# A vision-transformer block on one core: tile 0 behind four chunks, V's upper passes first, K in front of the sums, rounding on ACT

## What was changed

Embedding: four chunks go first for all tiles in place of three; ACT and DVE split the last chunk in two steps each. Tile 0 is normalised by DVE straight from PSUM; V's weights are split in another order, and PE makes V's upper passes of both halves of tile 0 first. V takes other banks. The sums of magnitudes, the gate and the signs of the feed-forward weights come later. Pairs: K comes ahead of the softmax sums on DVE; six passes of projection 2 stand ahead of the scores of pair 1; ACT rounds the projection weights of pairs 2 to 7 in place of GpSimd; the lower output weights are subtracted in other steps. Feed-forward: four buffers for ReLU in place of three, and some steps in another order.

```diff
...
-EARLY = 3
+EARLY = 4
...
-RELUS = 3
-TOGETHER = (1, PAIRS - 1)
-TILE_AFTER = {1: 2, 4: 3, 5: 4}
-COPY_AFTER = {1: 2, 3: 3, 4: 4}
+RELUS = 4
+TILE_AFTER = {1: 2, 4: 3, 6: 4}
+COPY_AFTER = {1: 2, 3: 3, 5: 4}
...
         S_BANK, T_BANK, Z_BANK, J_BANK = B[0:2], B[2:4], B[4:6], B[6:8]
-        V_BANK = [(B[5], B[2], B[3], B[4])[n % 4] for n in range(2 * NT)]
-        TOTAL = B[0][:, 40:42]
+        V_BANK = [B[n] for n in (5, 0, 1, 2, 3, 4, 5, 2, 3, 4)]
+        TOTAL = B[5][:, 0:2]
         XT_BANK = [B[6:8], [B[3], B[5]]]
...
-            def values_weights_lo(half, k):
+            def values_weights_lo(half):
                 c = slice(half * 512, half * 512 + 512)
-                pool.wait_ge(wvh_done, k + 1)
-                pool.tensor_tensor(wv_lo[:, k, c], wv_sb[:, k, c], wv_hi[:, k, c].bitcast(F32),
+                pool.wait_ge(wvh_done, 1)
+                pool.tensor_tensor(wv_lo[:, 0, c], wv_sb[:, 0, c], wv_hi[:, 0, c].bitcast(F32),
                                    ALU.subtract).then_inc(wv_late, 1)
...
+            values_weights_lo(0)
             inverse_root(0, rs0)
             inverse_root(1, rs0)
-            values_weights_lo(1, 0)
-            inverse_root(2, rs0)
-            values_weights_lo(1, 1)
-            inverse_root(3, rs0)
-            inverse_root(4, rs0)
+            values_weights_lo(1)
+            for i in range(2, NT):
+                inverse_root(i, rs0)
...
                 src = wqk_sb[:, j * KD * 256:(j + 1) * KD * 256]
-                if j >= 2:
-                    pool.wait_ge(proj_done, 4 * (j - 1))
-                pool.tensor_copy(wqk_hi[par][:, :], src).then_inc(wqh_done, 1)
-                pool.wait_ge(wqh_done, j + 1)
+                if j < 2:
+                    pool.tensor_copy(wqk_hi[par][:, :], src).then_inc(wqh_done, 1)
+                    pool.wait_ge(wqh_done, j + 1)
+                else:
+                    pool.wait_ge(wqh_late, j - 1)
                 pool.tensor_tensor(wqk_lo[par][:, :], src, wqk_hi[par][:, :].bitcast(F32),
...
-            pool.wait_ge(shift_ready, NT)
             pool.wait_ge(ld_wqk01, 16)
...
                 pool.wait_ge(h_ready, i + 1)
-                pool.wait_ge(xn_done, i + 1)
+                if i:
+                    pool.wait_ge(xn_done, i)
+                else:
+                    pool.wait_ge(xn_first, 1)
                 pool.tensor_tensor(h0[0:n, i, :], h0[0:n, i, :], rows[0:n, 0:DIM], ALU.add).then_inc(hb0_ready, 1)
...
             for j in range(PAIRS):
+                if j < 2:
+                    split_pair(j + 2, j % 2)
                 for h in range(2):
                     differences(j, h)
-                if j < PAIRS - 2:
-                    if j == 0:
-                        pool.wait_ge(ld_wqk, 16)
+                if 2 <= j < PAIRS - 2:
                     split_pair(j + 2, j % 2)
+                if j == 6:
+                    out_weights_lo(3)
                 for h in range(2):
                     divided(j, h)
-                if 2 <= j < 6:
-                    out_weights_lo(j - 2)
+                if j in (2, 4, 5):
+                    out_weights_lo((2, 4, 5).index(j))
...
                 n = TILES[t][1]
-                act.wait_ge(shift_ready, i + 1)
+                act.wait_ge(shift_ready, i)
                 act.wait_ge(h_ready, i + 1)
...
             inputs_hi(0, PIECE, XWC)
-            for k in range(1, KP):
+            for k in range(1, KP - 1):
                 inputs_hi(k, 0, XWC)
+            inputs_hi(KP - 1, 0, PIECE)
+            inputs_hi(KP - 1, PIECE, XWC)
             act.wait_ge(ld_small, 16)
...
             act.activation(first[0:FIRST, :], first_sb[:, :], ACT.Copy).then_inc(fh_done, 1)
-            for k in range(KD):
+            def values_weights_hi(k):
                 act.wait_ge(ld_wv[k], 16)
                 act.activation(wv_hi[:, k, :], wv_sb[:, k, :], ACT.Copy).then_inc(wvh_done, 1)
+
+            values_weights_hi(0)
             embedded(0)
+            values_weights_hi(1)
             embedded(1)
-            normalised0(0)
             transposed_hi(act, 0)
-            embedded(2)
             normalised0(1)
             transposed_hi(act, 1)
+            embedded(2)
+            values_out(0)
+            values_out(1)
+            normalised0(2)
             embedded(3)
-            normalised0(2)
-            values_out(0)
+            transposed_hi(act, 2)
             embedded(4)
-            transposed_hi(act, 2)
+            values_out(2)
             normalised0(3)
-            values_out(1)
             normalised0(4)
-            values_out(2)
             transposed_hi(act, 3)
...
                 act.wait_ge(proj_done, 4 * j + c + 1)
+                if (j, c) == (2, 0):
+                    act.wait_ge(s_done, 4)
                 act.activation(QT[:, c * HALF:(c + 1) * HALF], J_BANK[c][:, 0:HALF], ACT.Identity,
...
                                scale=SCALE).then_inc(exp_done, 1)
+
+            def pair_hi(j):
+
+                act.wait_ge(ld_wqk, 16)
+                act.wait_ge(proj_done, 4 * (j - 1))
+                act.activation(wqk_hi[j % 2][:, :], wqk_sb[:, j * KD * 256:(j + 1) * KD * 256],
+                               ACT.Copy).then_inc(wqh_late, 1)
...
                 values_out(at)
+                if at == 6:
+                    pair_hi(2)
                 if at == 7:
...
                         attended_hi(j - 2, part)
+                if 1 <= j < PAIRS - 2:
+                    pair_hi(j + 2)
                 for c in range(2):
...
                 for h in range(2):
-                    if j >= 1 and not (j in TOGETHER and h):
+                    if j >= 1:
                         transposed(j - 1, h)
-                    if j in TOGETHER and not h:
-                        transposed(j - 1, 1)
+                for h in range(2):
                     if 1 <= j < PAIRS:
...
                               ALU.subtract).then_inc(first_ready, 1)
-            inputs_lo(KP - 1, KP + 1, PIECE, XWC)
-
-            def values_weights_lo(half, k):
+            inputs_lo(KP - 1, KP + 2, PIECE, XWC)
+
+            def values_weights_lo(half):
                 c = slice(half * 512, half * 512 + 512)
-                dve.wait_ge(wvh_done, k + 1)
-                dve.tensor_tensor(wv_lo[:, k, c], wv_sb[:, k, c], wv_hi[:, k, c].bitcast(F32),
+                dve.wait_ge(wvh_done, 2)
+                dve.tensor_tensor(wv_lo[:, 1, c], wv_sb[:, 1, c], wv_hi[:, 1, c].bitcast(F32),
                                   ALU.subtract).then_inc(wv_ready, 1)
...
                 dve.wait_ge(rstd_ready, i + 1)
-                if i < NT:
+                if i == 0:
+                    dve.wait_ge(h_ready, 1)
+                    dve.tensor_scalar(xn[0:n, t, :], B[0][0:n, 0:DIM], mv[0:n, t, 0:1], w,
+                                      ALU.subtract, ALU.mult).then_inc(xn_first, 1)
+                elif i < NT:
                     dve.tensor_scalar(shift[0:n, t:t + 1], mv[0:n, t, 0:1], w, -1.0,
...
             together(variance0(0))
-            values_weights_lo(0, 0)
             together(variance0(1), refine0(0))
-            values_weights_lo(0, 1)
+            together(refine0(1))
+            transposed_lo(0)
+            values_weights_lo(0)
             together(variance0(2))
-            transposed_lo(0)
-            together(refine0(1))
-            together(refine0(2), variance0(3))
+            values_weights_lo(1)
             transposed_lo(1)
-            together(variance0(4), refine0(3))
+            together(variance0(3), refine0(2))
+            together(variance0(4))
+            transposed_lo(2)
+            together(refine0(3))
             together(refine0(4))
-            transposed_lo(2)
-            sum_of_magnitudes(0)
             transposed_lo(3)
             transposed_lo(4)
+            sum_of_magnitudes(0)
             for h in range(2):
-                dve.wait_ge(h_ready, h + 1)
+                dve.wait_ge(v_ready, h + 2)
                 dve.memset(S_BANK[h][:, :], 0.0).then_inc(zeros_ready, 1)
-            sum_of_magnitudes(1)
...
             keys(0, 1)
-            dve.wait_ge(total_done, 1)
-            dve.tensor_scalar(gate[:, 0:2], TOTAL, 1.0 / (DIM * FF), EPS,
-                              ALU.mult, ALU.add).then_inc(gam_done, 1)
-            dve.wait_ge(gam_done, 1)
-            dve.tensor_scalar(gate[:, 2:4], gate[:, 0:2], -0.5, None, ALU.mult).then_inc(gate_done, 1)
-            dve.wait_ge(gate_done, 1)
-            dve.tensor_scalar(gate[:, 0:2], gate[:, 0:2], 0.5, None, ALU.mult).then_inc(gate_ready, 1)
-            dve.wait_ge(gate_ready, 1)
+            sum_of_magnitudes(1)
+
+            def gates():
+                dve.wait_ge(total_done, 1)
+                dve.tensor_scalar(gate[:, 0:2], TOTAL, 1.0 / (DIM * FF), EPS,
+                                  ALU.mult, ALU.add).then_inc(gam_done, 1)
+                dve.wait_ge(gam_done, 1)
```

(105 more changed lines are left out.)

## The program it belongs to

```python
h = concat([cls, patches @ W.T + b]) + pos_embed          # 16 images x 37 tokens, 768 -> 256
h = h + attention(layernorm(h))                           # 16 heads of 64, causal, softmax
h = h + ffn(layernorm(h))

def attention(x):
    q, k, v = x @ W_Q + b_Q, x @ W_K + b_K, x @ W_V + b_V  # per head
    s = where(tril, q @ k.T / 8, -100000.)                # within an image of 37 tokens
    return sum over heads of W_O @ (softmax(s) @ v) + b_O

def quantize(W):
    return clip(round(W / (mean(abs(W)) + 1e-5)), -1, 1)
def ffn(x):                                               # 256 -> 1024 -> 256
    return relu(x @ quantize(W1).T + b1) @ quantize(W2).T + b2
```

## The kernel as it stood

| | before |
|---|---|
| time of the profiled execution | 122.2 us |
| its span | 120.2 us |
| PE busy | 114.8 us (95%) |
| PE weight load busy | 106.2 us (88%) |
| DVE busy | 85.8 us (71%) |
| GpSimd (POOL) busy | 68.6 us (57%) |
| ACT busy | 64.0 us (53%) |
| share of PE in the chain that ended last | 86% |
| granted PE clock, mean | 0.999 |

### One profiled run, no edit

One profiled execution on the slowest core, in us unless ns is written; L12 is line 12 of the kernel. 1 busy time (PEld: TensorE's weight loads), 2 busy tenths in 40 slices (PEclk: granted clock), 3 DMA queues, 4 the chain that ended last, 5 costly groups with the idle time before them and its releaser, 6 DMA issues.

```text
span 120.2 us, 4218 instructions
## 1 busy us (share of the span) xinstructions
PE 114.8 (95%) x1735; PEld 106.2 (88%) x1735; DVE 85.8 (71%) x215; ACT 64.0 (53%) x141; POOL 68.6 (57%) x97
## 2 busy tenths in 40 slices
PE   6989999999999999999999999999999999999990
PEld 6768997789877899999999999999999998999990
DVE  0649987879895898779797979777037898215382
ACT  4368845965035435566666665555230138986740
POOL 6100177399208839799999999646001147899000
PEclk9999999999999999999999999999999999999999
DMA  3899999984556530000000000000000000000014
GB/s 120 262 384 408 423 426 427 421 298 91 121 147 130 134 109 0 5 0 5 5 0 5 5 0 5 5 0 8 0 5 0 0 5 0 0 0 0 5 44 158
DMA packets 3946, 12.52 MB, mean 104 GB/s; under 512 B 914, under 2 KB 1545, under 8 KB 3416
## 3 DMA queue, kind: packets, MB, share of 16 engines
q1 hardware_dynamic: 3730, 11.78, 27.6%
q10 hardware_dynamic: 198, 0.47, 2.0%
HBM read 9.21 MB, written 0.61 MB: 82 GB/s over the span
## 4 chain that ended last, share of the span: by engine, by line
PE 86%; DMA 7%; SPq 2%; DVE 1%; issue 1%; ACT 1%; DVEq 0%
PE bank L942 23%; PE bank L1021 12%; PE bank L857 12%; PE bank L1080 8%; PE bank L1000 7%; PE bank L1065 7%; DMA xw_sb<-in_xw 7%; PE bank L984 5%; PE bank L970 5%; PE bank L823 4%; PE bank L835 2%; SPq L255 2%; ACT xw_hi L441 1%; PE bank L896 1%; DVE xw_lo L577 0%
## 5 line engine op out<-in xcount | busy, mean ns | idle before, releaser
L315 POOL TENSOR_TENSOR rs<-ve,power 128x1 f32<-128x1 f32 (+1 forms) x10 | 6.2, 621 | 27.1 <-DVE ve L607 27.1
L942 PE MATMUL bank<-xn_hi,wqk_hi 128*128 128x296 f32 x64 | 20.4, 319 | 0.0
L942 PE MATMUL bank<-xn_lo,wqk_hi 128*128 128x296 f32 x64 | 19.1, 299 | 0.0
L942 PE MATMUL bank<-xn_hi,wqk_lo 128*128 128x296 f32 x64 | 19.1, 299 | 0.0
L354 POOL TENSOR_TENSOR SM<-SM,top 128x296 f32<-128x296 f32 x16 | 12.0, 770 | 10.5 <-DVE top L733 10.5
L479 ACT ACTIVATE qk<-bank,cols 128x296 f32<-128x296 f32 x16 | 8.1, 508 | 10.5 <-PE bank L942 10.5
L359 POOL TENSOR_TENSOR probs<-probs,rinv 128x296 f32<-128x296 f32 x16 | 12.6, 806 | 1.6 <-DVE rinv L744 1.6
L942 PEld LDWEIGHTS bank<-xn_hi,wqk_hi 128*128 128x128 f32 x64 | 12.0, 188 | 0.6
L857 PE MATMUL bank<-wv_split,xn_hi 128*128 128x512 f32 (+1 forms) x40 | 12.5, 407 | 0.0
L942 PEld LDWEIGHTS bank<-xn_lo,wqk_hi 128*128 128x128 f32 x64 | 12.1, 189 | 0.1
L942 PEld LDWEIGHTS bank<-xn_hi,wqk_lo 128*128 128x128 f32 x64 | 12.0, 188 | 0.0
(11 more groups left out here) (90 smaller groups left out, 330.2 us busy)
## 6 DMA issues: line engine op xcount, KB each, us to landing
xw_sb<-in_xw SPq DMA_DIRECT2D x6, 424.0 KB, 6.3
w_sb<-in_w SPq DMA_DIRECT2D x2, 1024.0 KB, 10.9
wqk_sb<-in_wqk SPq DMA_DIRECT2D x1, 1536.0 KB, 15.3
Vc<-Vt SPq DMA_DIRECT2D x11, 128.0 KB
wv_sb<-in_wv SPq DMA_DIRECT2D x2, 512.0 KB, 7.0
wo_sb<-in_wo SPq DMA_DIRECT2D x1, 1024.0 KB, 18.0
wqk_sb<-in_wqk SPq DMA_DIRECT2D x1, 512.0 KB, 8.1
out<-late SPq DMA_DIRECT2D x4, 128.0 KB, 1.7
```

What stands on the lines that cost most here:

```text
L942: last = mm(J_BANK[half][:, 0:HALF], a[:, w], b[:, k, tok], start=(m == 0), stop=(m == len(terms) - 1))
```

## Measured

The edit cost 1.0% of the run time.

The changed kernel took 123.50 us (median of 6 executions, 122.46 to 125.57) against 121.88 us for the kernel before (121.46 to 122.38). The ratio is 1.0104, 95% interval 1.0073 to 1.0135.

The account below looks back on a forecast made before the run. TensorE was taken to bound the kernel nearly everywhere, so only its few gaps could be won: 0.15 + 0.45 + 0.2 + 0.15 = 0.95 us, less 0.25 us for new waits, 122.14 - 0.7 = 121.4 us, range 120.6 to 122.3.

Parts of the forecast that it names:

- the term for new waits: Whole kernel: 0.25 us taken off the summed gains of 0.95 us for new waits.
- The sum of the small gains: Embedding 0.15, projection products 0.45, K 0.2 and end 0.15 us: 0.95 us at best, before 0.25 us off.
- The embedding: Tile 0 behind chunk 4 of all tiles fills idle 0.41 and 0.26 us; most given back, 0.15 us gain booked.
- the feared wait: Embedding: tile 0's transpose, asked at 16.6, would wait for its normalisation ending near 17.2, giving back most of the gain.
- Six products of the next projection ahead of the scores of pair 1: Attention: they fill the 0.54 us over K on DVE and 0.14 us of issue; about 0.45 us won.
- K in front of the sums: Attention, later pairs' second half: K ahead of the sums takes some 0.2 us in all from small waits.
- The signs and the lighter GpSimd: ACT's rounding unloads GpSimd but no product waits for that: nothing; sums of magnitudes, gate and signs only move.
- The transposes of tile 0 in front of the feed-forward part: End: they took 0.38 us against 0.22 elsewhere; one more output pass ahead hides about 0.15 us.
- The strongest way to the other side: Later tile 0 and tile 2 refinement cost 1 us before the values, ACT roundings delay Q: 122.8 us; slower 0.14.

## Review

### Why the prediction was wrong

I forecast 121.4 us (120.6 to 122.3) with 0.50 for faster; the kernel takes 123.5 us, slower by over 0.5%, to which I gave 0.14. The step that failed is the term for new waits. I took off 0.25 us for all of them together, and the fourth ReLU buffer stood in no term, so it was put at nothing without a reason. My own rule was that another engine counts where it opens a gap for TensorE, and I did not ask which gap GpSimd could open in the feed-forward part. The runs showed one wait of 1.9 us there, behind a normalisation on DVE, and a fall of the clock behind it worth about 1.6 us more. The sum of the small gains was too low as well: 0.95 us at best, against 1.54 us measured.

**The main cause.** The change gives ReLU four buffers in place of three. ACT then no longer waits for GpSimd and makes its rounded hidden blocks early, so GpSimd, which subtracts each of them from the unrounded values, makes five subtractions in one unbroken run (100.36 to 103.85 us). The normalisation of the last tile, one DVE instruction of 80x256 issued at 100.97 us, is shut out until that run is over: 3.03 us in place of 0.95 us. TensorE waits 1.9 us for its result. The run ends there since ACT's next step needs TensorE's transposes of that very tile; ACT stood idle 1.64 us for them. With three buffers put back and nothing else the kernel took 120.69 us. With four buffers and one wait added on GpSimd, which lets DVE in behind the first subtraction, it took 120.24 us, and the same DVE instruction 0.41 us.

**The clock.** Behind the 1.9 us in which TensorE stood still, the granted clock went to its lower level in the profiled execution (0.59, 0.50, 0.50 and 0.71 in four stretches of 1 us). The mean granted clock was 0.982 to 0.986 in five of the first six executions of the changed kernel and in six of eleven more; those six took 124.30 us in the median, the other five 122.18 us. It never fell under 0.996 in 48 executions of the kernel before, nor in 41 of kernels without the long block. Against the 120.24 us without the block, the wait is therefore worth about 1.9 us. The fall of the clock is worth about 1.6 us: from the transposes of tile 4 to the last product TensorE took 15.73 us with it and 14.14 us in the kernel with the wait on GpSimd. The remaining 0.5 us between the two medians is not explained. The Trainium skill, "TensorE: Matmul & The Clock Gate", Part 1, says that the gate follows how busy TensorE has lately been; by that rule a long wait may cost more than its own length, and 14 of the 25 executions of kernels with the long block agree.

**Why the fourth buffer alone did no harm.** In the kernel before, four buffers changed nothing (121.77 against 121.78 us), although GpSimd then made eight subtractions without a gap. What differs is how long the input of GpSimd's next subtraction has been ready when that subtraction starts. While DVE was waiting, it was passed over with leads of 0.53, 0.55, 0.30 and 0.31 us (the changed kernel), 0.33 us (the kernel before, where the run then ended) and 0.25 us (the changed kernel with one copy more on ACT), and came in at leads of 0.19 us (the kernel before with four buffers) and 0.07 us (the extra copy again). Taking the lead away in the changed kernel by that copy gave 120.81 us; giving it to the kernel before with four buffers, by an idle fill of 0.47 us on GpSimd, gave 123.72 us. The change brought both: the fourth buffer, and ACT further ahead of GpSimd (the input of the first subtraction was ready 0.78 us ahead of its start, against 0.41 us in the kernel before with four buffers). Which of its other steps moved ACT ahead was not taken apart. An unlucky instant of issue does not explain it: issued 0.13 us later against the run (0.74 instead of 0.61 us behind its start) the instruction still took 2.89 us.

**The terms of the forecast.**
- The embedding: I booked 0.15 us, because tile 0's transpose would have to wait. The last one-hot product of the embedding ended 0.43 us earlier in the profiled execution (17.94 against 18.37 us), and between 17.22 and 17.87 us in six more profiles with the same embedding (18.03 and 18.33 us in two more with that of before); the term was too small. The chain of tile 0, from its statistics to its normalised rows, shrank from 3.29 us (13.59 to 16.88) to 2.61 us (14.29 to 16.90), by 0.68 us where I had estimated 0.3, and TensorE came to the transpose only at about 16.9 us, not at 16.6. So the feared wait was under 0.2 us there. It did come, with 0.4 us, in the profile of the changed kernel with three ReLU buffers. I had also read the idle time ahead of two weight loads (0.41 and 0.26 us) as TensorE's; for its products the profile lists 0.4 us for both.
- Six products of the next projection ahead of the scores of pair 1: I booked 0.45 us. From the first product of that stage to the transposes of pair 0 the chain took 6.41 us (38.06 to 44.47) and then 6.20 us (37.65 to 43.85), so it was worth 0.21 us. The 0.54 and 0.14 us for K did go away, but the scores themselves take 0.75 us where only 0.49 us of them stood behind K.
- K in front of the sums: I booked 0.2 us. In the kernel before the scores of pairs 2, 6 and 7 were cut by K (0.88, 0.84 and 0.91 us in place of 0.66), those of pairs 3, 4 and 5 were not; that is 0.65 us, of which the new wait of pair 6, below, takes back a part. With K put back behind the sums, in the kernel with the wait on GpSimd, the time rose by 1.13 us, more than in before since there all of the pairs 3 to 7 were cut. The mechanism held, and the term was too small.
- The signs and the lighter GpSimd: booked at nothing in the pairs. TensorE does wait 0.3 us for the division of pair 6, which also the kernel with the wait shows; it is outweighed.
- The transposes of tile 0 in front of the feed-forward part: 0.38 us became 0.22 us, as forecast.
- New waits: I took off 0.25 us for all of them. The one that decided cost 1.9 us, and the clock nearly as much again.

Without the block, with the wait on GpSimd, the whole change is worth 1.54 us (120.24 against 121.78 us), twice my 0.7 us. The strongest way to the other side that I had named, a later tile 0 and later Q, was not the one. The trace of the kernel before has the normalisation of the last tile at 0.95 us, twice the 0.41 us of the other four tiles, and I did not ask what made it so long.

**The rule behind it.** The Trainium skill, "SBUF — State Buffer", section "Who interferes with whom", states that DVE and GpSimd share a port pair, that a `tensor_scalar` of DVE can take a mode that needs it, and that the second one then blocks until the first has finished. The traces agree with the block and differ on its length: where the next subtraction's input was ready early enough, DVE stood through all changes from one subtraction to the next (four of them in the changed kernel), and not only to the end of the one that was running. That it is the port pair that DVE waits for, no run here shows by itself.

### What to carry to other kernels

An instruction that takes longer than its like beside a busy GpSimd is a warning: look up what GpSimd runs at that time, and how long its unbroken run could become if what now cuts it, here a buffer that ACT had to wait for, went away. Where DVE has a critical step beside a chain of GpSimd steps, make GpSimd wait for it at one place; here that wait turned a loss of 1.6 us into a gain of 1.5 us. And a wait of TensorE of about 2 us may be followed by the lower clock, so it is to be priced at up to nearly twice its length.

### What the runs showed of the hardware that was not expected

- A DVE instruction of 0.41 us was held for 3.03 us by five back-to-back subtractions of 0.73 us each on GpSimd, and ended 0.14 to 0.15 us behind the last of them in every run where it was held to the end (lengths 0.95, 2.48, 2.89, 3.02 and 3.03 us; the 0.95 us behind two subtractions, the 2.48 us behind four).
- Whether DVE came in between two subtractions went with how early the next one's input was ready: not at 0.25 us or more, but at 0.19 us or less, in the cases seen with DVE waiting. In the kernel with GpSimd started later it was passed over at leads of 0.57, 0.59 and 0.32 us as well. This is what went together in a few executions, not a measured threshold.
- The same program took 122.18 us in the median in some executions and 124.30 us in others, and the granted clock went with it (0.996 to 1.0 against 0.982 to 0.986). A wait of TensorE of this kind is not always followed by the lower clock: in the kernel before with four buffers and a later GpSimd the profile shows a wait of 1.4 us with the clock at 1.00 throughout.
- The profiled execution of the changed kernel has two stops of TensorE in the pairs stage, of 0.10 and 0.28 us in the chain, that no wait explains. The pieces of work around them are longer too: 2.20 us in place of 1.84 for twelve products of a projection, and 1.16 us in place of 0.66 for the scores of pair 5, 0.86 us together. The second profile of the same kernel has them at the same places, with 2.21 and 0.88 us; the kernel with the wait lacks them. Their cause was not tried, and which executions have them is not known.
